# Window attention in a two-layer image kernel: score product, attended transpose and maxima transpose at other places of the unit

**Trace summary.** How to read it: one execution, slowest core, us unless ns; L and a number is a source line. 1 busy time by engine, 2 the same in 40 slices (tenths; PEclk the granted TensorE clock), 3 DMA queues, 4 the chain that set the end, 5 groups by cost and what they waited for, 6 DMA issues and landing times.

```text
span 11680.6 us, 233170 instructions
## 1 busy us (share of the span) xinstructions
PE 9996.6 (86%) x92418; PEld 7930.8 (68%) x92418; DVE 7814.1 (67%) x11209; ACT 6975.6 (60%) x9665; POOL 3158.1 (27%) x1551
## 2 busy tenths in 40 slices
PE   6888888888888888888888888888888888888887
PEld 4666666666666666666666766666666666666666
DVE  5677676676766766667667676676676766766665
ACT  4556665566655666556666556665566655666555
POOL 1223232232222322223223222232232222322222
PEclk8999999999999999999999999999999999999998
DMA  2101111011111111110111101111011110111101
GB/s 43 35 21 23 35 37 35 21 23 36 37 35 25 18 36 36 36 30 13 37 36 36 36 18 26 36 37 35 21 23 36 37 35 21 23 36 37 36 21 21
DMA packets 1695777, 354.70 MB, mean 30 GB/s; under 512 B 1626000, under 2 KB 1629072, under 8 KB 1694608
## 3 DMA queue, kind: packets, MB, share of 16 engines
q1 hardware_dynamic: 1620880, 204.15, 11.5%
q10 hardware_dynamic: 73728, 134.25, 3.0%
HBM read 136.87 MB, written 134.22 MB: 23 GB/s over the span
## 4 chain that ended last, share of the span: by engine, by line
issue 38%; PE 29%; POOL 13%; DVE 12%; ACT 7%; ACTq 1%; SPq 1%; DMA 0%; POOLq 0%; DVEq 0%
POOL pr L1440 8%; PE large L728 6%; PE large L802 4%; DVE qm L1284 2%; PE large L592 2%; PE large L655 2%; PE large L719 2%; PE large L675 2%; PE large L659 1%; DVE g L1327 1%; PE large L732 1%; PE large L582 1%; PE small L699 1%; PE large L558 1%; ACT pr L1009 1%
## 5 line engine op out<-in xcount | busy, mean ns | idle before, releaser
L1440 POOL TENSOR_TENSOR pr<-pr 128x1024 bf16<-128x1024 f32 x1024 | 2023.9, 1976 | 6345.2 <-ACT pr L1009 6325.0
L728 PE MATMUL large<-qm,ks 128*128 128x256 f32 x8192 | 2911.6, 457 | 116.9 <-issue 110.6
L1009 ACT ACTIVATE pr<-large 128x1024 f32<-128x1024 f32 x1024 | 1048.7, 1024 | 1239.8 <-PE large L732 1227.1
L675 PE MATMUL large<-ks,qm 128*128 128x128 bf16 x8192 | 741.5, 259 | 954.7 <-ACT qm L956 579.0
L728 PEld LDWEIGHTS large<-qm,ks 128*128 128x128 f32 x8192 | 1447.2, 221 | 134.1 <-issue 133.4
L1284 DVE TENSOR_SCALAR qm<-qs,head 64x512 f32<-64x512 f32 x1024 | 919.8, 936 | 905.4 <-PE large L732 521.6
L1267 DVE TENSOR_REDUCE mx<-large 128x16 f32<-128x1024 f32 x1024 | 1205.6, 1219 | 451.3 <-PE large L675 439.1
L732 PEld LDWEIGHTS large<-mt,pick 128*128 128x128 bf16 x8192 | 874.2, 107 | 744.3 <-issue 186.6
L675 PEld LDWEIGHTS large<-ks,qm 128*128 128x128 bf16 x8192 | 641.4, 116 | 987.8 <-issue 986.5
L732 PE MATMUL large<-mt,pick 128*128 128x128 bf16 x8192 | 1215.4, 233 | 0.0
L571 PE MATMUL large<-qp,conv_w 128*128 128x512 bf16 x4608 | 1043.4, 380 | 14.7 <-DVE qp L1188 14.7
(11 more groups left out here) (138 smaller groups left out, 19128.1 us busy)
## 6 DMA issues: line engine op xcount, KB each, us to landing
gfo<-x SPq DMA_DIRECT2D x512, 256.0 KB, 4.1
out<-planes ACTq DMA_DIRECT2D x512, 256.0 KB, 2.2
vt<-vs SPq DMA_DIRECT2D x2048, 32.0 KB, 2.9
qm<-pos_t SPq DMA_DIRECT2D x16, 64.0 KB
ks<-c_eye SPq DMA_DIRECT2D x16, 32.0 KB
xt<-L_conv_W SPq DMA_DIRECT2D x2, 144.0 KB
dft_h<-c_dft_h SPq DMA_DIRECT2D x1, 128.0 KB
inv_h<-c_inv_h SPq DMA_DIRECT2D x1, 128.0 KB
```

What stands on the lines that cost most here:

```text
L675: last = nc.tensor.matmul(p[:, (2 * a + hp) * 128:(2 * a + hp + 1) * 128], q_hi, k_hi, start=True, stop=True)
L728: nc.tensor.matmul(o, ks[:, u % 2, 4 * s + a, :], qm[:, u % 2, 4 * s + a, :], start=True, stop=False)
L1009: act(pr[:, s, :, :], slots.get("st", 2 * u + s)[:, :].rearrange("p (a n) -> p a n", a=4), ACT.Exp)\
L1440: eng.tensor_tensor(w.bitcast(bf16)[:, 0::2], w, w.bitcast(bf16)[:, 1::2], ALU.subtract)\
```

**Starting point.**

| | before |
|---|---|
| median of 3 runs | 11684.92 us (11673.27 to 11689.68) |
| profiled execution, own time | 11682.45 us |
| its span | 11680.6 us |
| TensorE matmul busy | 9996.6 us, 86% |
| VectorE busy | 7814.1 us, 67% |
| ScalarE busy | 6975.6 us, 60% |
| GpSimd busy | 3158.1 us, 27% |
| mean granted TensorE clock | 0.92 of full speed |

**Task.**

```python
xw = windows(x1)                       # 256 windows an image, 64 tokens each, 32 channels
qkv = einsum('bnc,dc->bnd', xw, w_qkv) + b_qkv
q, k, v = heads(split(qkv, 3))
sim = einsum('bhic,bhjc->bhij', q * 8 ** -0.5, k) + pos_emb
attn = softmax(sim, axis=-1)
x1 = einsum('bhij,bhjc->bhic', attn, v)

fre = rfft2(x2); amp, pha = abs(fre), angle(fre)
x2 = abs(irfft2((amp * amp_w + amp_b) * exp(1j * (pha * pha_w + pha_b))))   # small constants left out

x = x + conv(quantise(gn(x)))                                # layer 0
x = x + concat([x1, x2]) @ proj_w.T + proj_b                 # layer 1, x1 and x2 from gn(x)
```

**Modification.** On TensorE, `scores(u + 1)` now stands behind the first half of `weights(u)`, where before `scores(u + 2)` stood at the end of unit u. `attended(u - 1)` and `maxima(u + 1)` stand ahead of the second half of `weights(u)`. ScalarE's copies follow that order, its steps of the spectrum (but the first) and the layer-0 sizes move behind the first exponential of a unit, and three of its spectrum steps stand in a later or earlier unit by the table `LATE_STEP`. VectorE begins a unit with `row_max(u + 1)` and `normalise(u - 1, 1)`. No instruction is added or removed in an image.

```diff
+LATE_STEP = {1: 1, 4: 3, 6: 5, 9: 1, 12: 3, 14: 5}
...
 # TensorE: the forward transform that opens the next image
                         if nxt and g == 4:
                             maxima(0, img, 1)
-                            scores(1, img, 1)
...
 # TensorE: one unit (plan_section changes in the same way)
                         weights(u, 0)
+                        if u + 1 < UNITS:
+                            scores(u + 1, i, 0)
                         if u not in (0, MIDDLE + 1):
                             weigh(u - 1, 1)
                         if layer0:
                             input0(INPUT_AT[u])
                         if u + 2 < UNITS:
                             project(u + 2, i, 0)
-                        if u + 2 < UNITS:
+                        if u not in (0, MIDDLE + 1):
+                            attended(u - 1)
+                        if u + 1 < UNITS:
                             maxima(u + 1, i, 0)
                         weights(u, 1)
-                        if u + 2 == UNITS:
-                            maxima(u + 1, i, 0)
                         if layer0:
                             input0(INPUT_LATE_AT[u])
                             conv(CONV_AT[u])
-                        if u not in (0, MIDDLE + 1):
-                            attended(u - 1)
                         weigh(u, 0)
-                        if u + 2 < UNITS:
-                            scores(u + 2, i, 0)
...
 # ScalarE: one unit
                         exponentials(u, 0)
+                        if u in LATE_STEP:
+                            spectrum(u // 8, LATE_STEP[u])
                         if layer0:
+                            sizes(ABS_AT[u])
                             input0(INPUT_AT[u])
                         if u + 2 < UNITS:
                             queries_values(u + 2, i, 0)
+                        if u not in (0, MIDDLE + 1):
+                            attended(u - 1)
+                        if u + 1 < UNITS:
+                            maxima(u + 1, i, 0)
                         if u + 2 < UNITS:
-                            maxima(u + 1, i, 0)
                             keys(u + 2, i, 0)
                         exponentials(u, 1)
                         if u + 2 < UNITS:
                             queries(u + 2, i)
-                        if u + 2 == UNITS:
-                            maxima(u + 1, i, 0)
                         if layer0:
                             input0(INPUT_LATE_AT[u])
-                        if u not in (0, MIDDLE + 1):
-                            attended(u - 1)
                         if u + 3 < UNITS and u != MIDDLE:
                             window(u + 3, i, 0)
-                        if u % 8:
-                            spectrum(u // 8, u % 8)
-                        if layer0:
-                            if u == 4:
-                                root(0)
-                            sizes(ABS_AT[u])
+                        if layer0 and u == 4:
+                            root(0)
...
 # VectorE: one unit
+                        if u + 1 < UNITS:
+                            row_max(u + 1, i, 0)
+                        if u not in (0, MIDDLE + 1):
+                            normalise(u - 1, 1)
+                        if layer0 and u == 5:
+                            scale(0)
                         if u == MIDDLE + 1:
                             spectrum(1, 0, 0)
                             spectrum(1, 1, 0)
                         elif u != MIDDLE:
                             spectrum(u // 8, u % 8, 0)
-                        if u not in (0, MIDDLE + 1):
-                            normalise(u - 1, 1)
-                        if u not in (MIDDLE, MIDDLE + 1):
-                            spectrum(u // 8, u % 8, 1)
                         if u + 2 < UNITS:
                             queries(u + 2, i)
                             value_rest(u + 2, i, 0)
+                        if u not in (MIDDLE, MIDDLE + 1):
+                            spectrum(u // 8, u % 8, 1)
                         if layer0:
                             input0(INPUT_AT[u])
                             input0(INPUT_LATE_AT[u])
                             if u == 2:
                                 column_means(0)
-                            if u == 5:
-                                scale(0)
                             conv(CONV_AT[u])
...
                         normalise(u, 0)
-                        if u + 2 < UNITS:
-                            row_max(u + 2, i, 0)
...
 # VectorE: ahead of the next image
                         value_rest(u, n, 1)
-                        row_max(u, n, 1)
+                        if u == 0:
+                            row_max(u, n, 1)
```

More of the change, by code:

```diff
@@ L282, in fwd @@
                         job("mt", 0, act_mt, 1, 1)
-                        scores(1, 1)
             def inv(j):
@@ L319, in plan_section @@
                     job("st", 2 * u, act_exp, 2 * u + 1)
+                    if u + 1 < UNITS:
+                        scores(u + 1)
                     if u not in (0, MIDDLE + 1):
@@ L325, in plan_section @@
                         job("qkv", u + 2, dve_v, u + 3)
-                    if u + 2 < UNITS:
+                    if u not in (0, MIDDLE + 1):
+                        job("ot", u - 1, act_cat, u)
+                    if u + 1 < UNITS:
                         job("mt", u + 1, act_mt, u + 2)
                     job("st", 2 * u + 1, act_exp, 2 * u + 2)
-                    if u + 2 == UNITS:
-                        job("mt", u + 1, act_mt, u + 2)
                     if layer0:
@@ L333, in plan_section @@
                         conv(CONV_AT[u])
-                    if u not in (0, MIDDLE + 1):
-                        job("ot", u - 1, act_cat, u)
                     weigh(u, 0)
-                    if u + 2 < UNITS:
-                        scores(u + 2)
                     if layer0 and u in STAT_AT:
```

**After the run.** Slower: a run takes 3.6% more time than it did.

The changed kernel takes 12,092.67 us (median of 4 runs, 12,080.64 to 12,102.37); the kernel before takes 11,679.1 us beside it. The ratio is 1.0355, with a 95% interval of 1.0337 to 1.0373. That is 414 us more, or 12.9 us for each of the 32 images.

A forecast was written before the change was run, and what follows sets the result against it. TensorE was taken to bound the kernel in most places, with VectorE close behind in the units. Gains of 7 and 3 us less 2 us gave net 8 us an image, 256 us off 11,685: 11,430 us, range 11,150 to 11,700.

The forecast's parts named there:

- The scores' wait would be covered: Scores matmuls: most of their 28.7 us wait an image, mostly for ScalarE's masked queries, covered by work put in between.
- VectorE enters the loop through the maxima and the normalisation behind them: Within a unit, the maxima transpose, second weights half and attended transpose now wait for VectorE's maxima (2.35 us) and normalisation.
- What VectorE has to give bounds the gain, and units 0 to 8 get half of it, 7 us: Units 0 to 8: VectorE, busy 26.9 of 30 us, can give 13 us; about half, 7 us, is gained.
- 3 us more at unit 8, by the scores leaving the gap ahead of the middle section: Unit 8: a further gain of 3 us an image, as the scores leave the gap before the middle section.
- The convolution units would lose about 2 us by a longer chain through VectorE: Units 9 to 14 with a convolution: little idle TensorE time; longer VectorE chain costs about 2 us in all.
- The way to the other side: Convolution units' loop 1.4 us longer in each of six, units 0 to 8 gain nothing: 11,950 us; chance of slower 0.18.

**Why the prediction was wrong.**

The forecast was 11,430 us, 2% faster; measured were 12,093 us, 3.6% slower. The main cause is the order of VectorE's queue in units 6 to 8, helped by ScalarE's. There the layer-0 quantisation passes stand in front of the row maxima. In one image of each trace these units took 43.9 us before and 55.8 us after, 11.9 us more; if every image does the same that is 381 of the 414 us (in the next image it was 13.4 us). With the passes alone moved behind the maxima and the normalisation of the next unit the kernel took 11,880 us, 212 us less, and the units 46.5 us. With the passes moved so, and ScalarE's layer-0 sizes back at the end of the unit, the kernel took 11,711 us: 382 us were back, and units 6 to 8 took 42.7 and 46.1 us in two images.

**The scores' wait would be covered: right.** It fell from 954.7 to 272.4 us over the run. It was not mostly a wait for ScalarE's masked queries, as the prediction had it: by the row it used that was 14.2 of 28.7 us, and 8.8 us were for the value residuals from VectorE, in the convolution units.

**VectorE enters the loop through the maxima and the normalisation behind them: right as a mechanism, and it is the loss.** In the changed kernel TensorE waited 957 us for that normalisation ahead of the attended transpose. With this transpose alone put back the kernel still took 11,926 us, and 612 us of waiting had moved to the maxima transpose. With both transposes behind the second half of the weights product it took 11,579 us, 1% faster than before the change.

**What VectorE has to give bounds the gain, and units 0 to 8 get half of it, 7 us: this is the step that failed.** Units 0 to 8 went from 134.5 to 148.7 us in one image of the two traces, 14 us more where 7 us less was forecast. The step took a busy share (26.9 of 30 us) as the limit and didn't ask in which order the work lies. In units 6 to 8 of the changed kernel VectorE is busy 42.2 of 55.8 us; it has time, but it comes to the maxima late. In unit 6 the scores were ready 8.3 us before VectorE began to reduce them, since a pass of the spectrum, a normalisation and four quantisation passes were ahead in the same queue; TensorE waited 9.0 us. Before the change the maxima had a unit of slack, and stood in front of the quantisation passes of their unit. The Trainium skill says, in PSUM — Partial Sum Buffer, section Engine vs sequencer instructions, that the queues of ScalarE and VectorE are strictly first in, first out. The trace agrees: the ready reduction, 8.3 us late, ran behind the passes that stood ahead of it.

**3 us more at unit 8, by the scores leaving the gap ahead of the middle section: not got.** Unit 8 itself became 2.8 us longer, as it is one of the units with late maxima; the middle section with unit 9 took 57.6 in place of 60.0 us.

**The convolution units would lose about 2 us by a longer chain through VectorE: near enough.** From the start of the weights product of unit 9 to that of unit 15, which stands at the same place in both orders, an image took 91.4 us before and 92.3 us after, one more group of scores (1.1 us) among them. The scores had waited there 8.8 us for the value residuals from VectorE; that wait is gone, and 6.3 us of waiting for the normalisation came in its place. The way to the other side that the prediction named, 11,950 us by a longer loop in these units, had the loop right and the units wrong: it is units 6 to 8 that have quantisation passes in VectorE's queue.

**The moves on ScalarE were left out of the sum.** The sizes put back alone gave 93 us, the later quantisation alone 212 us, both 382 us. An image was also taken as 354 us, which was the length of the stretch that was read; from the first maxima transpose of one image to that of the next it is 361 us on average.

**What is still open.** With the scores and their maxima alone put back the kernel took 12,098 us, no better. Units 6 to 8 took 53.7 us there although the maxima had their slack again: TensorE waited 11.4 us of them for the masked queries from ScalarE. By the trace the layer-0 sizes in ScalarE's queue and the quantisation passes in front of VectorE's normalisation both lengthen these units in that run; no run shows how much is due to each. So in the changed kernel it is the late row maxima that cost the time, but they are not the only way by which the new orders can cost it. With both transposes behind the second half, the order that was 1% faster than before, units 6 to 8 still took 52.9 us. The spectrum steps that moved on ScalarE (four of them to the next unit) were not tried by themselves, and neither was the later quantisation together with the transposes behind the second half.

**What to carry to other kernels.**

When a change makes an engine's result due earlier, read what stands ahead of it in that engine's queue, unit by unit, with the durations at that place; a busy share over a stretch doesn't show it. Work that is due late goes behind work that is due soon, and a producer that moves ahead is worth only as much as the consumer that moves with it can be served. An order that was harmless because of slack can cost once the slack is gone. And when two orders are compared by stretches, the marks have to stand at the same place in both: a mark that moved made the convolution units look 5.3 us shorter here.

**What was not expected of the hardware.**

The same VectorE pass takes 0.70 us alone and up to four times as long beside GpSimd. In the changed kernel the second quantisation pass doubled on average and the masked-query pass halved, with the same work. VectorE's groups, before and then after:

```profile
L1284 DVE TENSOR_SCALAR qm<-qs,head 64x512 f32<-64x512 f32 x1024 | 919.8, 936 | 905.4 <-PE large L732 521.6 <-ACT vs L937 373.2 <-DVE planes L1221 6.4
...
L1181 DVE TENSOR_SCALAR qp<-gfo 128x1024 bf16<-128x1024 f32 x256 | 178.8, 699 | 8.8
```

```profile
L1277 DVE TENSOR_SCALAR qm<-qs,head 64x512 f32<-64x512 f32 x1024 | 447.8, 475 | 1413.3 <-PE large L729 1026.5 <-ACT vs L932 375.1
...
L1174 DVE TENSOR_SCALAR qp<-gfo 128x1024 bf16<-128x1024 f32 x256 | 360.4, 1408 | 8.8
```

What ran beside the 2.76 us pass, and beside a pair of row maxima that kept its usual length, in the timeline of after:

```profile
5109.85 3.75 POOL L1434 TENSOR_TENSOR pr<-pr 128x1024 bf16<-128x1024 f32 x2
...
5111.68 2.34 DVE L1260 TENSOR_REDUCE mx<-large 128x16 f32<-128x1024 f32 x2
...
5147.43 2.85 POOL L1464 TENSOR_TENSOR planes<-planes 128x1040 f32<-128x1040 f32 x1 [2.79 <-ACT planes L989]
```

The GpSimd product from 5147.43 to 5150.28 covers most of the pass from 5148.07 to 5150.83, while the row maxima, which read PSUM, took 2.34 us with a GpSimd operation under way. The Trainium skill, SBUF — State Buffer, section Who interferes with whom, says that a `tensor_scalar` can run in a mode that takes the port pair which VectorE shares with GpSimd, so that one blocks the other, and that a `tensor_reduce` never does on trn2; the trace agrees in its times with both. The new order moved part of these collisions from the masked queries to the passes in front of the row maxima, and so made the late maxima later. In unit 6 that is 2.1 us for the quantisation pass (2.76 in place of 0.70) and 1.7 us for the spectrum pass at 5142.78, which ran beside a GpSimd product from 5142.74 (2.42 in place of 0.70). With the quantisation alone moved one unit later none of its second passes collided (178.8 us over the run in place of 360.4), so the 212 us that this gave back come from the order and from the shorter passes together; the runs don't tell them apart.
